# A second pass over the upper tiles of an adjacency matrix: y1 split once, lower parts in place, and hand-overs in units of 2048 columns

**Profile.** The page is one execution under the profiler, slowest core; times in us unless marked ns, Lnnn a source line. Parts: engine busy times, 40 slices in busy tenths (PEclk is TensorE's granted clock), DMA queues, the critical chain, the costliest instruction groups (busy, mean ns, idle before and its releaser), DMA issues.

```text
span 3076.3 us, 29524 instructions
## 1 busy us (share of the span) xinstructions
PE 2731.0 (89%) x9604; PEld 1614.8 (52%) x9604; DVE 2307.8 (75%) x946; ACT 1054.2 (34%) x1265; POOL 1060.7 (34%) x758
## 2 busy tenths in 40 slices
PE   0246889999888888889999999999999989999998
PEld 0123334444577665555666666666666644444444
DVE  5888888764677775999999999999898970435334
ACT  0000000000566664445666666666666630000000
POOL 0000000000466662003545544455454524775510
PEclk9867899999999998999999999999999999999999
DMA  9999999886688880003333333333333459999984
GB/s 404 387 388 389 399 409 382 345 297 239 232 311 313 314 313 20 0 7 94 100 113 102 109 116 99 113 105 120 102 112 100 122 229 336 373 361 345 336 330 160
DMA packets 95442, 701.97 MB, mean 228 GB/s; under 512 B 12716, under 2 KB 26076, under 8 KB 61980
## 3 DMA queue, kind: packets, MB, share of 16 engines
q1 hardware_dynamic: 85884, 680.13, 59.2%
q0 software_dynamic: 9504, 21.22, 2.1%
HBM read 692.83 MB, written 8.47 MB: 228 GB/s over the span
## 4 chain that ended last, share of the span: by engine, by line
PE 59%; DVE 8%; POOL 3%; issue 2%; ACT 2%; DMA 1%; SPq 0%; DVEq 0%; ACTq 0%; POOLq 0%
PE score_ps L1072 22%; PE prod_ps L954 16%; PE prod_ps L1089 9%; PE prod_ps L1030 5%; PE score_ps L1064 4%; DVE top_at L797 3%; DVE top L793 3%; POOL y_stage_l L435 2%; DVE lower_ring L733 1%; ACT upper_ring L528 1%; DMA late_ring<-adj_tiles 1%; PE score_ps L1004 1%; PE score_ps L1013 0%; PE score_ps L1132 0%; PE score_ps L1123 0%
## 5 line engine op out<-in xcount | busy, mean ns | idle before, releaser
L459 POOL TENSOR_TENSOR lower_quarters<-quarters,upper_piece 128x512 fp32r<-128x512 f32 x416 | 538.8, 1295 | 532.0 <-ACT upper_piece L577 531.1
L954 PE MATMUL prod_ps<-ring,y 128*128 128x512 f32 x1152 | 522.5, 617 | 112.2 <-DMA ring<-adj_tiles 91.3
L684 DVE TENSOR_TENSOR col_acc<-col_acc,ring 128x4096 f32<-128x4096 f32 x112 | 495.6, 4425 | 121.2 <-DMA ring<-adj_tiles 120.4
L954 PE MATMUL prod_ps<-late_ring,y_late 128*128 128x512 f32 x1024 | 442.0, 593 | 3.2 <-DMA late_ring<-adj_tiles 3.2
L954 PEld LDWEIGHTS prod_ps<-ring,y 128*128 128x128 f32 x1152 | 227.4, 199 | 400.6 <-issue 379.0
L1072 PE MATMUL score_ps<-z_h,z_stage_h 128*128 128x512 f32 x1024 | 378.7, 451 | 0.0
L593 ACT COPY scores_odd<-score_ps 128x1024 f32<-128x1024 f32 x256 | 259.0, 1014 | 261.8 <-PE score_ps L1072 236.1
L593 ACT COPY scores_even<-score_ps 128x1024 f32<-128x1024 f32 x256 | 258.8, 1013 | 255.0 <-PE score_ps L1072 237.5
L733 DVE TENSOR_TENSOR lower_ring<-whole_ring,upper_ring (+1 forms) x56 | 255.2, 4561 | 98.8 <-ACT upper_ring L528 97.7
L1072 PE MATMUL score_ps<-z_l,z_stage_h 128*128 128x512 f32 x1024 | 324.1, 398 | 0.0
L954 PEld LDWEIGHTS prod_ps<-late_ring,y_late 128*128 128x128 f32 x1024 | 193.7, 190 | 241.4 <-issue 239.8
(11 more groups left out here) (112 smaller groups left out, 2844.5 us busy)
## 6 DMA issues: line engine op xcount, KB each, us to landing
ring<-adj_tiles SPq DMA_DIRECT2D x128, 2048.0 KB, 9.7
late_ring<-adj_tiles SPq DMA_DIRECT2D x76, 2048.0 KB, 9.4
whole_ring<-adj_tiles SPq DMA_DIRECT2D x56, 2048.0 KB, 8.3
quarters<-adj_tiles SPq DMA_DIRECT2D x208, 512.0 KB, 4.0
x_y<-x_part SPq DMA_DIRECT2D x12, 512.0 KB, 3.7
y<-x_part SPq DMA_DIRECT2D x1, 4096.0 KB, 13.7
work<-d_row POOLq DMA_DIRECT2D x8, 512.0 KB, 8.5
y_rows<-x_y SPq DMA_DIRECT2D x8, 512.0 KB, 5.4
```

The source lines that it names most:

```text
L459: nc.gpsimd.tensor_tensor(lower_quarters[:, b, at_c], quarters[:, b, at_c], upper_pieces[i % 4][:, :].bitcast(fp32), ALU.subtract).then_in ...
L684: nc.vector.tensor_tensor(col_acc[:, :], col_acc[:, :], ring_slot(n, h), ALU.add).then_inc(s_summed, 1)
L954: last = nc.tensor.matmul(prod_ps[:, ds((m % 2) * SB + c * BANK, BANK)], stationary(b), moving(b * SB + c * BANK), start=start and b == 0, ...
```

**Starting point.**

| what | before |
|---|---|
| median of 3 runs | 3070.15 us (3070.13 to 3074.97) |
| the profiled execution | 3078.01 us, span 3076.3 us |
| TensorE busy, share of the span | 2731.0 us, 89% |
| VectorE busy | 2307.8 us, 75% |
| ScalarE busy | 1054.2 us, 34% |
| GpSimd busy | 1060.7 us, 34% |
| second reading, first to last product matmul | 777.7 to 1171.5 us |
| HBM traffic | 692.83 MB read, 228 GB/s over the span |

**Task.**

```python
def _lap_mul(A, x):
    d = 1.0 / jnp.sqrt(jnp.sum(A, axis=-1))
    return d[:, None] * (A @ (d[:, None] * x))

z = leaky_relu(_lap_mul(A, x) @ W1 + b1, negative_slope=0.1)
sq = jnp.sum(z * z, axis=-1)
S = jnp.exp(-jnp.sqrt(jnp.maximum(sq[:, None] + sq[None, :] - 2.0 * (z @ z.T), 0.0) + 1e-10) / 2.0)
S = jnp.where(ranks_of(-S) < 4, S, 0.0)          # the 4 nearest rows of each row
out = _lap_mul(S + A, x) @ W2 + b2
return layernorm(x + out)
```

**Modification.** The upper and lower parts of `y1` are made once for each of the seven column blocks, at the first tile that needs them, and kept: the upper parts in ring space that has become free, the lower parts over `y1` itself. ScalarE makes the upper ones and VectorE the lower ones; GpSimd does no arithmetic in this stretch. The lower part of a tile half is written over the loaded half, in the same three slots, so a slot is free for the next load when TensorE has used it (`s_prod_half`), where before it was free when VectorE had read it (`s_lower`). ScalarE and VectorE hand over 2048 columns at a time. The products of a super row stay in one PSUM accumulation, added to `conv1_t` once a row (7 additions, 28 before). The first upper parts come ahead of `keep_row` of the last low row. The loops of this stretch are unrolled, and the first layer and squares have other places among the products. The core of the diff:

```diff
-        lower_ring = at("lower_ring", C + 4 * SB * WORD, [P, 2 * HCOLS], fp32r)
         whole_ring = at("whole_ring", C + (4 * SB + 2 * HCOLS) * WORD, [P, 3 * HCOLS])
+        lower_ring = at("lower_ring", C + (4 * SB + 2 * HCOLS) * WORD, [P, 3 * HCOLS], fp32r)
         upper_ring = at("upper_ring", C + (4 * SB + 5 * HCOLS) * WORD, [P, 2 * HCOLS], fp32r)
+        y1_l = at("y1_l", A, [P, N], fp32r)
+        y1_h = at("y1_h", C + 4 * SB * WORD, [P, (SUPERS - 2) * SB], fp32r)
+        y1_h_last = at("y1_h_last", 6 * ROWS + SB * WORD, [P, SB], fp32r)
...
-            def load_high(k, j):
-                m = high_product(k, j)[0]
+            for k, j in high_tiles():
                 for h in range(2):
-                    v = high_half(k, j, h)
-                    if isinstance(v, int) and v < 3:
+                    v = row_start(k) + j * 2 + h
+                    free = [(s_prod_half, v + (2 * LOW - 2))]
+                    if v < 3:
                         free = [(s_prod_half, v + (2 * LOW - SLOTS + 1)), (s_summed, v + (2 * TILES1 - SLOTS + 1))]
-                    else:
-                        free = [(s_lower, v - 2)]
-                    load_half(m + TILE_OF, down(k), high_column(k, j), h, whole_slot(v), free)
-
-            load_high(1, 0)
-            load_high(2, 0)
-            load_high(2, 1)
-            with sp.Fori(3, SUPERS) as k:
-                with sp.Fori(0, k) as j:
-                    load_high(k, j)
+                    load_half(TILES1 + v // 2, down(k), down(k) + 1 + j, h, whole_slot(v), free)
...
-            def lower_y(k, j):
-                for h in range(2):
-                    pool.wait_ge(s_staged, high_half(k, j, h) + 1)
-                    nc.gpsimd.tensor_tensor(
-                        y_stage_l[:, h, :], y1[:, ds(high_column(k, j) * (PER * F) + h * (HALF * F), HALF * F)],
-                        y_stage_h[:, h, :].bitcast(fp32), ALU.subtract).then_inc(s_ylow, 1)
...
-            def upper_y(k, j, h):
-                act.wait_ge(s_prod_half, high_half(k, j, h) + (2 * LOW - 1))
-                nc.scalar.copy(y_stage_h[:, h, :], y1[:, ds(high_column(k, j) * (PER * F) + h * (HALF * F), HALF * F)]
-                               ).then_inc(s_staged, 1)
-
-            def upper_tile_half(k, j, h):
-                v = high_half(k, j, h)
-                if isinstance(v, int) and v < 2:
+                nc.scalar.activation(z_sq[:, :], conv1_t[:, down(k) * SB:(down(k) + 1) * SB], ACT.Square
+                                     ).then_inc(s_zsq, 1)
+
+            def upper_y(gg):
+                act.wait_ge(s_y1, gg + 1)
+                if gg < SUPERS - 1:
+                    act.wait_ge(s_prod_half, 2 * LOW)
+                nc.scalar.copy(y1_upper(gg), y1[:, gg * SB:(gg + 1) * SB]).then_inc(s_y1h, 1)
+
+            def upper_half(v):
+                act.wait_ge(s_tile[v % 2], (TILES1 + v // 2) * 16 + 16)
+                if v < 2:
                     act.wait_ge(s_prod_half, v + (2 * LOW - 3))
                 else:
                     act.wait_ge(s_upper_used, v - 1)
-                    act.wait_ge(s_lower, v - 1)
-                act.wait_ge(s_tile[h], high_product(k, j)[0] * 16 + (TILE_OF * 16 + 16))
-                nc.scalar.copy(upper_slot(v), whole_slot(v)).then_inc(s_upper, 1)
-
-            def upper_parts(k, j, after):
-                upper_y(k, j, 0)
-                upper_tile_half(k, j, 1)
-                upper_y(k, j, 1)
-                if after is not None:
-                    upper_tile_half(after[0], after[1], 0)
+                    act.wait_ge(s_lower, 2 * v - 2)
+                for q in range(2):
+                    nc.scalar.copy(upper_slot(v, q * 2 * SB, 2 * SB), whole_slot(v, q * 2 * SB, 2 * SB)).then_inc(s_upper, 1)
+
+            for ii in range(SUPERS - 1):
+                root(ii)
+                keep_row(ii)
+            root(SUPERS - 1)
+            upper_y(SUPERS - 1)
+            upper_half(0)
+            upper_half(1)
+            keep_row(SUPERS - 1)
+            for v in range(2, row_start(SUPERS)):
+                for k in range(2, SUPERS):
+                    if v == row_start(k):
+                        upper_y(SUPERS - k)
+                upper_half(v)
+                for k in range(1, SUPERS):
+                    if v == row_start(k) + 3:
+                        pre_activation(k - 1)
+                    if v == row_start(k) + 4:
+                        square(k - 1)
...
+            def add_row(k):
+                dve.wait_ge(s_prod_half, 2 * LOW + row_start(k + 1))
+                dve.wait_ge(s_added, LOW + tri(k - 1))
+                target = conv1_t[:, down(k) * SB:(down(k) + 1) * SB]
+                nc.vector.tensor_tensor(target, target, prod_ps[:, (k + 1) % 2 * SB:((k + 1) % 2 + 1) * SB], ALU.add
+                                        ).then_inc(s_added, k)
...
-            def lower_tile_parts(k, j):
-                for h in range(2):
-                    v = high_half(k, j, h)
-                    dve.wait_ge(s_upper, v + 1)
-                    dve.wait_ge(s_prod_half, v + (2 * LOW - 1))
-                    nc.vector.tensor_tensor(lower_slot(v), whole_slot(v), upper_slot(v).bitcast(fp32),
+                nc.vector.tensor_copy(sq[:, down(k) * PER:(down(k) + 1) * PER], sums_ps).then_inc(s_sq, 1)
+
+            def lower_y(gg):
+                dve.wait_ge(s_y1h, SUPERS - gg)
+                dve.wait_ge(s_prod_half, 2 * LOW)
+                nc.vector.tensor_tensor(y1_l[:, gg * SB:(gg + 1) * SB], y1[:, gg * SB:(gg + 1) * SB],
+                                        y1_upper(gg).bitcast(fp32), ALU.subtract).then_inc(s_y1l, 1)
+
+            def lower_half(v):
+                for q in range(2):
+                    dve.wait_ge(s_upper, 2 * v + q + 1)
+                    nc.vector.tensor_tensor(lower_slot(v, q * 2 * SB, 2 * SB), whole_slot(v, q * 2 * SB, 2 * SB),
+                                            upper_slot(v, q * 2 * SB, 2 * SB).bitcast(fp32),
                                             ALU.subtract).then_inc(s_lower, 1)
...
+            lower_half(0)
+            lower_y(SUPERS - 1)
+            lower_half(1)
+            lap(0)
+            for v in range(2, row_start(SUPERS)):
+                for k in range(2, SUPERS):
+                    if v == row_start(k):
+                        lower_y(SUPERS - k)
+                lower_half(v)
+                for k in range(1, SUPERS):
+                    if v == row_start(k + 1):
+                        add_row(k)
+                        lap(k)
+                    if v == row_start(k) + 3:
+                        leaky(k - 1)
+                    if v == row_start(k) + 5:
+                        copy_sq(k - 1)
+            add_row(last)
+            lap(last)
...
+            def high_pass(k, j, h, q, i, still, moving):
+                v = row_start(k) + j * 2 + h
+                for b in range(q * 2, q * 2 + 2):
+                    for c in range(SB // BANK):
+                        at_ps = (k + 1) % 2 * SB + c * BANK
+                        last = nc.tensor.matmul(
+                            prod_ps[:, at_ps:at_ps + BANK], still(b), moving(v, b * SB + c * BANK, BANK),
+                            start=j == 0 and h == 0 and i == 0 and b == 0,
+                            stop=j == k - 1 and h == 1 and i == 2 and b == HALF - 1)
+                return last
+
+            def high_half(k, j, h):
+                v, gg = row_start(k) + j * 2 + h, down(k) + 1 + j
+                pe.wait_ge(s_y1h, SUPERS - gg)
+                for q in range(2):
+                    pe.wait_ge(s_upper, 2 * v + q + 1)
+                    high_pass(k, j, h, q, 0, lambda b: y1_upper(gg, (h * HALF + b) * F, F), upper_slot)
+                    pe.wait_ge(s_y1l, SUPERS - gg)
+                    used = high_pass(k, j, h, q, 1, lambda b: y1_l[:, (gg * PER + h * HALF + b) * F:
+                                                                    (gg * PER + h * HALF + b + 1) * F], upper_slot)
+                used.then_inc(s_upper_used, 1)
+                for q in range(2):
+                    pe.wait_ge(s_lower, 2 * v + q + 1)
+                    done = high_pass(k, j, h, q, 2, lambda b: y1_upper(gg, (h * HALF + b) * F, F), lower_slot)
+                done.then_inc(s_prod_half, 1)
+
+            for k, j in high_tiles():
+                if j == 0:
+                    pe.wait_ge(s_added, tri(SUPERS - 1) if k == 1 else LOW + tri(k - 2))
                 for h in range(2):
-                    v = high_half(k, j, h)
-                    passes = ((y_stage_h, upper_slot, s_staged), (y_stage_l, upper_slot, s_ylow),
-                              (y_stage_h, lower_slot, s_lower))
-                    for i, (still, moving, ready) in enumerate(passes):
-                        if i == 0:
-                            pe.wait_ge(s_upper, v + 1)
-                        pe.wait_ge(ready, v + 1)
-                        for b in range(HALF):
```

(140 more changed lines are left out.)

**Outcome.** The edit saved 1.6% of the run time.

| what | after |
|---|---|
| median of 4 runs | 3023.90 us (3020.60 to 3026.77) |
| beside it, the kernel before, 4 runs | 3072.56 us (3070.13 to 3075.73) |
| ratio after to before, 95% interval | 0.9841 (0.9824 to 0.9858) |
| the profiled execution | 3024.51 us, span 3022.7 us |
| TensorE busy, share of the span | 2717.9 us, 90% |

The kernel is 48.7 us faster. The lines that answer to those of before follow, the timeline first (it answers to the earlier trace rows): start us, us, engine, line, operation, out<-in, count, idle before.

The account below looks back on a forecast made before the run. TensorE was taken to bound the second reading: 326 us of work plus 15 to 30 us of waits, about 348 us against 399, about 51 us less; forecast 3019 us, 8 times in 10 between 3004 and 3042 us.

Parts of the forecast that it names:

- the overlap of loads: Second reading: a load (8.3 us) and its first 2048 columns' copy (about 1.9 us) just fit two TensorE halves, 10.9 us.
- The bound and the sum: Second reading: TensorE nearest its limit; 326 us of work and 15 to 30 us of waits, about 348 us.
- small matmuls: On TensorE in the second reading: first layers about 13 us and squares 9 us, beside the product matmuls.
- 15 to 30 us of waits: Second reading: TensorE's remaining waits on loads and at row changes, added to 326 us of work.
- One small term: Squares on TensorE in the second reading: 1.3 us seven times, 9 us.
- 5 us for the earlier start: Start of second reading: first upper parts made during the last full-precision products, so TensorE starts about 5 us earlier, high clock.
- The stages behind: Stages after the second reading keep their length, so the gain of about 51 us reaches the end whole.
- The slot that is held longer: Second reading: in-place lower parts hold a slot until TensorE is done; load and first copy just fit 10.9 us.
- The rival: Second reading: longer-held slots leave two of three working, 8.5 us a half, 82 us more, 3152 us; chance of slower 0.04.
- The step that missed: Second reading: TensorE's waits before product matmuls are mostly lower parts of y1 on GpSimd, then upper parts on ScalarE.

**Why the prediction was right, and where its reasons were not.**

The forecast was 3019 us with a range of 3004 to 3042 us; 3023.9 us was measured. The total, the bound and the overlap of loads came out. Which part of the change pays most did not.

**The main cause.** The change feeds TensorE without stops in the second reading, which TensorE bounds. Its idle time between the first and last product matmul fell from 43.5 to 9.1 us, and the stretch from 394.2 to 348.0 us. Taken back alone in the kernel after, the hand-over in units of 2048 columns costs most: 3050.4 us, 26.5 us of the 48.7 us gained, with 21.9 us of idle time for TensorE in place of 9.1. The lower parts of y1 made for each half on GpSimd cost 12.3 us (3036.2 us), and the old order at the start 7.3 us (3031.2 us). All three taken back together cost 30.2 us (3054.1 us). These prices overlap and must not be added.

**The bound and the sum: right.** The prediction took TensorE as the bound: 24 matmuls a half at 5.43 us a half, 326 us of pure work with the small matmuls, and 15 to 30 us of waits, about 348 us in all. The stretch took 348.0 us, a pass of eight matmuls 1.81 us as before. The 22 us above the pure work lie inside the stated 15 to 30, but they are not mainly waits on loads and at row changes: TensorE was idle for 9.1 us, and the rest is busy time, with product matmuls that took longer than fed ones. That this term came out in size is partly luck. One small term was too low: a group of squares takes 1.70 us from its start to the next matmul, not 1.3, which makes 3 us over seven groups. Its 5 us for the earlier start were about right. With only that order put back the kernel took 7.3 us more. TensorE had 4.0 us without work at the seam of the two readings; the granted clock behind it was 0.80 instead of 1.00, but the stretch was no longer for it (347.9 us).

**The stages behind: right.** They were to keep their length, and they took 1904.4 us before and 1903.7 us after.

**The slot that is held longer: right in size.** Lower parts in place keep a slot until TensorE has used it, and the prediction found that a load and the copy of 2048 columns just fit into two TensorE halves. ScalarE did wait 116.2 us for loads, and TensorE hardly felt it (4.0 us of waits for the upper parts). The rival, 8.5 us a half and 3152 us in all, did not come: the stretch had 5.8 us a half. But the fit depends on the units. With whole halves of 4096 columns handed over in the same slots, a half took 6.2 us, and TensorE's wait for the tile's lower parts went from 9.5 to 43.4 us.

**The step that missed: which part pays.** The prediction named GpSimd's lower parts of y1 as the main wait, since 66.1 us of TensorE's idle time ended with them, and gave the finer units no price of their own, though its fit of the loads rested on the first 2048 columns. On the kernel before, the subtraction moved to VectorE brought 10.0 us (3062.7 us), and the finer units alone 17.3 us (3055.5 us). In the kernel after, the units are worth over twice what GpSimd is. That the total was right all the same needed no such share: the sum went by TensorE's work and not by the parts. The idle time before an instruction names who came last, not what is gained when that wait is removed: behind GpSimd stood the next wait. (The move to VectorE also put VectorE behind ScalarE's late copies of y1, for which it waited 64.9 us, so the 10.0 us are not a clean price.) The clearest case is the kernel before with ScalarE's copy of y1 moved ahead of the pre-activation. It lost five stops of about 3 us behind the first layers, TensorE's wait for GpSimd rose from 66.1 to 80.2 us, and it took 3071.7 us, no different from before.

**The same part seems to pay in two ways.** In the kernel before, GpSimd's 128x512 subtraction waits for VectorE's running instruction: its median fell from 5.31 to 2.33 us when VectorE's instructions were halved, and TensorE's wait for it from 66.1 to 31.3 us. With the subtraction on VectorE, the finer units brought no more time (3063.7 us against 3062.7 us). They did cut TensorE's idle time by 7.1 us, but its busy time rose by 7.2 us at a granted clock of 0.96 instead of 0.98, so GpSimd's wait as the only way is not shown. In the kernel after, the round of a held slot fits the price: 18.4 us of load, whole copy, whole subtraction and last pass over three slots give 6.1 us a half, and 6.2 us was measured. No run changed the slots to test it. The Trainium skill, page "SBUF — State Buffer", section "SBUF: two separate sides", says that of a VectorE instruction with two SBUF inputs and a GpSimd instruction that reads SBUF, the one that starts first holds their shared ports for the whole instruction, and the other blocks. The traces agree, in both directions: a GpSimd subtraction begun 0.24 us behind one of VectorE ended 1.12 us behind its end, and the longest of VectorE's took 5.52 us in place of 4.43. The Trainium skill, page "Perfetto Trace Analysis", section "Optimizing Scalar/DVE Operations", says that breaking up instructions may get work done sooner where ScalarE or VectorE isn't saturated but causes bubbles on other engines. The 26.5 us here agree with that.

**What stays open.** With the three parts taken back together, the kernel was still 15.5 us faster than the kernel before (3054.1 against 3069.6 us), about a third of the gain. This belongs to the kept upper parts of y1, the lower parts in place, the row sums kept in PSUM and the unrolled loops, which were not separated. VectorE's load is hardly it: on a version of the kernel before with that subtraction on VectorE and cut to 8 of 512 columns (it leaves out the correction by the lower part of y1), VectorE did 29 us less work and the time moved by 2.5 us. One sign is seen in the traces only: behind each of seven first layers TensorE's weight loads stopped for 2.6 to 3.0 us in the kernel before, and for 0.24 us in the kernel after. These stops are still there in every version of the kernel before that takes GpSimd's part away, some 20 us in all, and what they cost there is not separated either.

**What to carry to other kernels.**

Where one engine bounds a stretch and the others prepare its operands in whole buffers, work out the round of one buffer (load, each preparation, last use) and divide it by the number of buffers. If it comes near the bound, try smaller units of hand-over: here they were worth 26.5 us, and two pieces of 2048 columns cost VectorE 4.57 us against 4.56 for one. A wait named in the trace is priced by removing it and not by its sum, since the next one may stand right behind it; and parts that each take away a wait of the same engine are not added. When an edit shortens the idle time and the total stays, look at the granted clock of the stretch before calling the edit worthless.

**What the runs showed of the hardware.**

GpSimd's 128x512 subtraction took 1.29 us at its shortest, 5.31 us at the median beside VectorE's subtractions of 4096 columns, and 2.33 us beside those of 2048. It also held up VectorE: the longest of its 4.42 us subtractions took 5.52 us, which is 1.1 us more, and with GpSimd idle none took over 4.43 us. So here a short instruction on the one engine cost the other up to 1.1 us, about its own length, and was itself stretched to the end of the other's and some 1.1 us beyond. When GpSimd was free to run a half ahead, its median beside VectorE's 4096 columns was 1.3 to 2.0 us (mean 2.5, against 4.4 in the kernel before). The work of both engines was the same, so what the exclusion costs depended here on when each was released.
